# Four graph layers on one core: the third pass goes by rising tile count of its blocks, with each finished block's dense work inside it

## The chip, the cores and the metric

The kernel runs on one core of a Trainium2 chip. The metric is the device time in microseconds of one execution. Engines are named as in the profile: PE is TensorE's matmul, PEld its weight load, DVE VectorE, ACT ScalarE, POOL GpSimd, SP the sync engine, which issues DMAs and counts semaphores.

## The reference

A graph has 12500 nodes with 96 features and 200000 edges, sorted by their destination node. Four layers follow each other, and each is added to `x`:

```python
h = maximum(layernorm(x), 0); x = x + L0(h)   # sum of h[src] * edge_weight, then [h, sum] @ w.T + b
h = maximum(layernorm(x), 0); x = x + L1(h)   # sum of relu(h[src] + edge_attr @ We + be); h + sum; two products; batch norm; relu
h = maximum(layernorm(x), 0); x = x + L2(h)   # softmax aggregation, below
h = maximum(layernorm(x), 0); x = x + L3(h)   # attention over the edges, one head, and tanh
```

The third layer, which the change is about, is for each feature on its own:

```python
m = relu(feat[src]) + 1e-7
a = exp(m - max) / sum of exp(m - max) over the edges of dst
out = (feat + sum of a * m) @ W + b
```

The kernel leaves out the maximum: it sums `exp(m)` and `exp(m) * m` per destination and divides once at the end.

## The kernel before

**Tiles, blocks and steps.** Nodes lie in 98 blocks of 128 (node within the block = partition). Edges lie in 1563 tiles of 128 in the order of their destinations. A step is one tile with one block that it reaches; a tile over a block's border has two steps. There are 1660 steps, padded to 1664: 104 iterations of 16 (`RING`), and they run in the order of the blocks, so a block's steps follow each other.

**A pass.** Each layer has one pass over all steps. First the table of the layer (a row per node) is written to DRAM by SP, in seven chunks of 14 blocks (L428). POOL gathers the 128 rows of each tile's sources with an indirect DMA (L481), after `tab_wr` says that the table is written (L469 to L481), into a ring of 32 slots (64 in the last pass). PE multiplies a one-hot matrix of the step (`sel`, built by DVE from the destinations, L1095 or L1098) with the rows (L609), and DVE adds the result to the accumulator of the block (L1128). In the second pass the edge products are added to the rows first (L1113) and a relu follows (L791). In the third pass ACT makes `exp` of each gathered tile (L829), DVE the product (L1119), and PE sums both at once, 192 columns wide. The fourth pass (attention) has stages of its own over batches of 16 steps (L1215 to L1288).

**What sets the order.** Every engine runs its own program in order; semaphores join them. SP follows the tiles (`follow_tiles`): in groups of 4 it waits until they have landed (`gat`), raises `tiles_in`, stages the indices of later tiles, waits until the group before has been used (`used`), and raises `tiles_out`. ACT waits for `tiles_in` and raises `step_ready` for four steps (`follow_steps`). POOL waits for `tiles_out` every 4 tiles, and every 8 tiles for staged indices. `pipelined` runs stages with a lag each over all steps: one-hots are made two or three steps ahead of the adds. Tables on one partition each give the block of a step, its slot, the tile that it needs and the step that ends a tile (`block_of_step`, `slot32_of_step`, `t1_of_step`, `done_of_tile`); they are worked out in the set-up.

**Memory.** One buffer `R` of 3 x 96 x 98 words a partition holds `H` (last third), and in the first two thirds the accumulators: `A`, then `A2` with 192 words a block in the third pass. The set-up rows, the third pass's accumulators and the ring of the fourth pass (`ring3`) share these two thirds. `gathered` is the ring of the first three passes.

**Between the passes.** `dense(d)` takes block after block: ACT stages 96 columns, PE turns them, DVE copies, PE multiplies, DVE adds to `X`; layer norm for the next layer goes chunk by chunk. Between pass 3 and 4 there are two: first DVE inverts the sums of exp (L1036), POOL multiplies and adds `H` (L469, L471), `dense(2)` multiplies by `W3` and makes the layer norm, and then `dense(3)` multiplies by `w4x` (weights and both attention vectors), which gives the fourth table, `H3`, of 98 words a row. Before pass 3 batch norm and layer norm fill the gap: DVE scales each chunk (L982), ACT applies relu (L820), SP writes it. DVE clears both halves of the accumulators (L1132, L1133) while the table is written. Before pass 4 it clears `A3` (L1208) after a comparison over all steps (L1207).

## Time and profile before

| | us |
|---|---|
| median of 3 runs | 8741.13 (8738.39 to 8753.92) |
| the profiled execution | 8737.1 |
| its span | 8735.2 |
| busy: POOL, PE, DVE, ACT | 6051.6, 5832.4, 5575.1, 2209.7 |
| first and last start of a gather in passes 1 to 3 | 124.9 and 6400.2 |
| first and last start of a gather in pass 4 | 6680.5 and 8639.5 |

The span is the time from the first to the last instruction of the profiled execution. A timeline gives the start in us from the span's start, the duration, the engine, the line of the kernel, the output and input, and in brackets the idle time before with what ended it; "issue" is time in which the engine waited for nothing that the profile shows. A group has its busy us in total and mean ns of one after the bar, then the idle time before.

### The profile page before, as it was taken

To read this page: it belongs to the slowest core of one execution; us is meant where nothing else is said; L and a number is where in the kernel's file an instruction comes from. 1 tells how busy PE (TensorE), PEld (TensorE's weight loads), DVE (VectorE), ACT (ScalarE), POOL (GpSimd) and SP (SyncE) were. 2 spreads that over 40 slices of the span, in tenths; PEclk is the share of its full clock that TensorE was granted. 3 is DMA by queue.
4 is the path that set the end of the run, shared out by engine and by line. 5 is a ranking of instruction groups with operands and counts; after the bars stand their busy time and mean duration, and the time that the engine had idled before them with its cause. 6 is when DMAs were issued, how large, how long until landed. Compare 5 with 4: busy or idle time off the path is not lost.

```text
span 8735.2 us, 185344 instructions
## 1 busy us (share of the span) xinstructions
PE 5832.4 (67%) x18518; PEld 4010.2 (46%) x18519; DVE 5575.1 (64%) x21911; ACT 2209.7 (25%) x7658; POOL 6051.6 (69%) x6313
## 2 busy tenths in 40 slices
PE   3777777778665566556546666767755777777775
PEld 2444444446444444444424444434434555555554
DVE  5555555555666666666776666666676777777677
ACT  0000000001222222222333333333332333333334
POOL 4777777774577777777257777777743777777775
PEclk6555555555555555555655555555555555555555
DMA  6433333332333333333121111111102222222222
GB/s 106 97 96 95 95 95 96 95 95 69 73 82 81 81 81 82 81 81 82 23 48 40 40 40 40 40 40 40 40 13 53 70 69 69 69 69 70 68 70 62
DMA packets 950739, 597.11 MB, mean 68 GB/s; under 512 B 760095, under 2 KB 823103, under 8 KB 950688
## 3 DMA queue, kind: packets, MB, share of 16 engines
q0 software_dynamic: 200896, 311.00, 16.4%
q10 hardware_dynamic: 564918, 250.29, 10.9%
q1 hardware_dynamic: 184874, 35.32, 2.3%
q14 instruction: 42, 0.34, 0.0%
q8 instruction: 9, 0.15, 0.0%
HBM read 486.57 MB, written 109.40 MB: 68 GB/s over the span
## 4 chain that ended last, share of the span: by engine, by line
POOL 60%; issue 25%; DVE 5%; PE 4%; DMA 3%; POOLq 1%; DVEq 1%; ACT 1%; SPq 0%; ACTq 0%
POOL gathered_rows L481 47%; POOL R L481 13%; DMA R<-table,staged_index 2%; PE PS L557 1%; DVE R L1036 1%; PE PS L572 1%; DMA gathered_rows<-table,staged_index 0%; DVE ln_mean L962 0%; DVE ln_rstd L971 0%; POOLq L479 0%; PE PS L565 0%; PE PS L566 0%; DVE R L966 0%; PE PS L577 0%; PE PS L609 0%
## 5 line engine op out<-in xcount | busy, mean ns | idle before, releaser
L481 POOL DMA_INDIRECT gathered_rows<-table,staged_index x4689 | 4460.3, 951 | 1864.5 <-issue 1417.4
L609 PE MATMUL PS<-work 128*128 128x96 f32 (+1 forms) x6656 | 2539.5, 520 | 1510.5 <-ACT work L791 785.7
L609 PEld LDWEIGHTS PS<-work 128*128 128x128 f32 x6656 | 1622.8, 303 | 2427.2 <-DVE work L1119 1267.9
L1128 DVE TENSOR_TENSOR R<-R,PS 128x96 f32 (+1 forms) x4992 | 1432.7, 287 | 867.9 <-PE PS L609 745.6
L481 POOL DMA_INDIRECT R<-table,staged_index x1563 | 1483.8, 949 | 584.1 <-issue 451.7
L649 PE MATMUL PS<-gathered_rows,work 128*128 128x98 f32 x3328 | 1169.6, 471 | 474.2 <-ACT gathered_rows L881 395.2
L609 PE MATMUL PS<-gathered_rows,work 128*128 x3328 | 927.9, 431 | 478.6 <-ACTq L737 264.1
L1098 DVE TENSOR_SCALAR work<-iota,dst_in_block 128x128 f32<-128x128 f32 x3328 | 1036.0, 311 | 303.8 <-issue 294.3
L609 PEld LDWEIGHTS PS<-gathered_rows,work 128*128 128x128 f32 x3328 | 761.2, 312 | 986.9 <-issue 980.8
L649 PEld LDWEIGHTS PS<-gathered_rows,work 128*128 128x128 f32 x3328 | 855.8, 318 | 646.6 <-ACT gathered_rows L881 419.3
L1113 DVE TENSOR_TENSOR work<-gathered_rows,R 128x96 f32<-128x96 f32 x1664 | 434.1, 261 | 671.4 <-ACTq L737 635.2
L791 ACT ACTIVATE work<-work 128x96 f32<-128x96 f32 x1664 | 470.3, 283 | 1501.6 <-DVE work L1113 1455.5
L829 ACT ACTIVATE work<-gathered_rows,cols 128x96 f32 x1664 | 597.7, 372 | 955.5 <-DVE work L1098 813.3
L881 ACT ACTIVATE gathered_rows<-R,batch_columns 128x97 f32 x1664 | 609.0, 373 | 393.1 <-issue 384.5
L1095 DVE TENSOR_SCALAR work<-iota,dst_in_block,weight_of_step 128x128 f32<-128x128 f32 x1664 | 609.8, 372 | 139.0 <-issue 139.0
L1288 DVE SCALAR_TENSOR_TENSOR R<-R,batch_columns,PS 128x98 f32 x1664 | 513.7, 309 | 274.0 <-PE PS L649 265.6
L1119 DVE SCALAR_TENSOR_TENSOR work<-gathered_rows,work 128x96 f32<-128x96 f32 x1664 | 433.2, 260 | 354.8 <-ACT work L829 343.0
L594 PE MATMUL PS<-R 128*128 128x384 f32 x832 | 624.7, 853 | 21.5 <-DMA R<-in_eaT 20.2
L706 ACT COPY work<-R 128x96 f32 (+1 forms) x98 | 26.2, 267 | 2037.5 <-DVE R L1128 1995.0
L850 ACT COPY batch_columns<-R 128x1 f32 x1664 | 297.0, 179 | 828.5 <-issue 422.3
L1277 DVE TENSOR_SCALAR work<-iota,dst_in_block 128x128 f32<-128x128 f32 x1664 | 494.3, 297 | 0.2
L1215 DVE TENSOR_SCALAR work<-R,cols 128x128 bf16<-128x128 bf16 x1664 | 453.9, 274 | 28.9 <-DMA R<-dst_rows_of_step 15.0
(205 smaller groups left out, 4117.1 us busy)
## 6 DMA issues: line engine op xcount, KB each, us to landing
edge_products<-R ACTq DMA_DIRECT2D x416, 192.0 KB
R<-edge_products ACTq DMA_DIRECT2D x1664, 48.0 KB
gathered_rows<-table,staged_index POOLq DMA_INDIRECT x4689
R<-dst_rows_of_step ACTq DMA_DIRECT2D x208, 256.0 KB
R<-in_eaT ACTq DMA_DIRECT2D x416, 64.0 KB
R<-table,staged_index POOLq DMA_INDIRECT x1563
table<-R SPq DMA_DIRECT2D x21, 672.0 KB, 4.8
staged_index<-src_of_tile SPq DMA_DIRECT2D x784, 4.0 KB
```

Of the source, the lines that this page charges most:

```text
L481: pool.indirect_dma_start(ering[L][:, k, 0:W], None, tab[L], bass.IndirectOffsetOnAxis(ap=ib[:, k % COLS:k % COLS + 1], axis=0)).then_inc( ...
L594: pe.matmul(PS[:, 4 + q, 0:4 * D], eaq[:, q, :], wquad, start=True, stop=True).then_inc(ea_mm, 1)
L609: pe.matmul(PS[:, k % 4, 0:W], sel[:, k % 4, :], rhs, start=True, stop=True).then_inc(summed[L], 1)
L649: pe.matmul(PS[:, k % 4, 0:D + 2], sel[:, k % 4, :], scaled[:, k, :], start=True, stop=True).then_inc(summed[3], 1)
L791: act.activation(msg[:, k % 4, 0:D], pre[:, k % 4, 0:D], ACT.Relu).then_inc(msg_rdy, 1)
L829: act.activation(ewk[:, k % 4, 0:D], ering[2][:, bass.DynSlice(slot, 1), :].rearrange("p a f -> p (a f)"), ACT.Exp, bias=col[:, 3:4]).then ...
L881: act.activation(scaled[:, k, 0:D + 1], slot_rows(sregs[HALF:RING], k)[:, 0:D + 1], ACT.Copy, scale=pp[:, k // RING, k % RING:k % RING + 1 ...
L1095: dve.tensor_scalar(sel[:, k % 4, :], iota[:, :], dstl[:, bass.DynSlice(s, 1)], wst[:, bass.DynSlice(s, 1)], ALU.is_equal, ALU.mult).then_ ...
L1098: dve.tensor_scalar(sel[:, k % 4, :], iota[:, :], dstl[:, bass.DynSlice(s, 1)], None, ALU.is_equal).then_inc(sel_rdy, 1)
L1128: dve.tensor_tensor(ab, ab, PS[:, k % 4, 0:W], ALU.add).then_inc(added, 1)
L1277: dve.tensor_scalar(sel[:, k % 4, :], iota[:, :], dstl[:, bass.DynSlice(g * SPAN + k, 1)], None, ALU.is_equal).then_inc(sel_rdy, 1)
L1288: dve.scalar_tensor_tensor(out=ab, in0=ab, scalar=facB[:, k // RING, k % RING:k % RING + 1], in1=PS[:, k % 4, 0:D + 2], op0=ALU.mult, op1= ...
```

## The change

The third pass visits the blocks by rising number of their tiles, the last block at the end. Its order is worked out by DVE and PE in three pauses of pass 1, after iterations 24, 48 and 72 (`order_blocks`, `order_tiles`, `order_steps`: the rank of each block among 98, the place of each tile and step, and the tables of block, slot, tile and last step in that order). After pass 1 the sources are gathered again in the new order of tiles (13 gathers), turned by PE and copied by DVE, and stored as `src_by_size`. The row tables go to DRAM and are loaded ahead of pass 3, those of the old order ahead of pass 4.

The table of pass 3 holds exp and product, 192 words a row: `A2` is filled chunk by chunk before the pass by ACT and DVE and written from there. The ring of pass 3 has 16 slots of 192 words. PE sums the gathered rows directly.

A job is the dense work of one block for both layers: inverse, division, addition, turn, product, addition to `X`, mean, centring, square sum, reciprocal root (by Ln and Exp with one Newton step), turn with relu, product with `w4x`, scaling, and a table row of the fourth pass written by ACT. From iteration 11 on (`WAIT`), each iteration does the job that is 11 behind; 5 jobs follow after the last iteration. The fourth pass itself and its end are unchanged but for where `H` and the scores lie.

```diff
-SLOTS = (32, 32, 32, 64)
+SLOTS = (32, 32, 16, 64)
+WAIT = 11
...
+        TAILN = NB - (ITERS - WAIT)
...
+        def PAUSES(*fns):
+            return [(24 * (i + 1), fn) for i, fn in enumerate(fns)]
+
+        def with_jobs(eng, stages, load, jobs):
+            top, earliest = max(s[0] for s in stages), min(s[0] for s in stages)
...
+            def body(g, limit, depth):
+                for j in range(RING):
+                    issue(g, top + j, limit)
+                    for at, late, fn in jobs:
+                        if at == j and late <= depth:
+                            fn(g - late if isinstance(g, int) else g + (-late), None)
...
+            with eng.Fori(0, WAIT) as g:
+                body(g, STEPS, -1)
+            body(WAIT, STEPS, 0)
+            with eng.Fori(WAIT + 1, ITERS - 1) as g:
+                body(g, STEPS, 1)
+            body(ITERS - 1, RING, 1)
+            for at, late, fn in jobs:
+                if late:
+                    fn(ITERS - 1, None)
+            for at, late, fn in jobs:
+                for i in range(TAILN):
+                    fn(ITERS + i, i)
...
+                if L == 2:
+                    sp.wait_ge(added, 2 * (STEPS + 1))
+                    sp.wait_ge(s_rstored, 16 * 7)
+                    for i, t in enumerate((block_of_step, slot32_of_step, t1_of_step, done_of_tile)):
+                        sp.dma_start(t, rows_dram[i:i + 1, :]).then_inc(s_rloaded, 16)
+                    sp.wait_ge(s_idx, 32)
...
+            pool.wait_ge(s_dp, 5 + 3 * SCH)
+            pool.iota(count, pattern=[[1, SW]], base=0, channel_multiplier=0, allow_small_or_imprecise_dtypes=True).then_inc(s_io, 1)
             for L in range(4):
-                W = (D, D, D, D + 2)[L]
-                if L == 3:
-                    for c in range(CH):
-                        e, m = A2[:, cut(c), 0:D], A2[:, cut(c), D:2 * D]
-                        pool.wait_ge(dv_inv, (c + 1) * DU)
-                        pool.tensor_tensor(e, e, m, ALU.mult).then_inc(message, 1)
-                        pool.wait_ge(message, c + 1)
-                        pool.tensor_tensor(H[:, cut(c), :], H[:, cut(c), :], e, ALU.add).then_inc(dv_div, 1)
-                pool.wait_ge(tab_wr[L], 16 * CH)
+                W = (D, D, 2 * D, D + 2)[L]
+                if L == 1:
+                    pool.wait_ge(order_v, 13)
+                    for c in range(SCH):
+                        pool.indirect_dma_start(psrc[:, c, :].bitcast(I32), None, src, bass.IndirectOffsetOnAxis(ap=ti[:, c:c + 1], axis=0))\
+                            .then_inc(s_er, 16)
+                pool.wait_ge(tab_wr[L], 16 * CH if L < 3 else 16 * NB + 16)
...
+                    with_jobs(pe, [(0, sum_tile)], None, [
+                        (7, 0, lambda g, i: turn(0, g, i)), (10, 0, lambda g, i: project(0, g, i)),
+                        (15, 0, lambda g, i: turn(1, g, i)), (1, 1, lambda g, i: project(1, g, i))])
...
             for c in range(CH):
                 act.wait_ge(ln_scl, 2 * CH + c + 1)
-                act.activation(H[:, cut(c), :], H[:, cut(c), :], ACT.Relu).then_inc(tab_ready[2], 1)
+                link(act.activation(H[:, cut(c), :], H[:, cut(c), :], ACT.Relu))
+                act.activation(A2[:, cut(c), 0:D], H[:, cut(c), :], ACT.Exp, bias=col[:, 3:4]).then_inc(h_new, 1)
...
+            def deviation_root(g, i):
+                cols = job_place(i)[5]
+                act.wait_ge(jv, of_job(JV, "centred", g, i))
+                act.activation(job_place(i)[0], job_place(i)[1], ACT.Square, accum_out=cols[:, 7:8]).then_inc(ja, 1)
...
+            with_jobs(act, [(0, follow_steps(2))], None, [
+                (10, 0, lambda g, i: turned_copy(0, g, i)), (14, 0, deviation_root), (2, 1, lambda g, i: turned_copy(1, g, i)), (4, 1, place_rows)])
...
+                    with_jobs(dve, [(0, one_hot), (2, add)], load_by_size, [
+                        (4, 0, message_rows), (10, 0, norm_rows)])
...
+            lagged(CH, (0, lambda c: scale(2, c)), (2, exp_times))
+            dve.wait_ge(tab_wr[2], 16 * CH)
...
             steps(2)
-            dense(2)
-            dve.wait_ge(h_new, CH)
-            dense(3)
+            dve.wait_ge(s_rloaded, 16 * 7)
+            dve.wait_ge(ja, of_job(JA, "placed", ITERS, TAILN - 1))
...
-            dve.wait_ge(s_nbl, 16)
+            dve.wait_ge(s_nbl, 32)
             link(dve.tensor_scalar(wst[:, :], wst[:, :], col[:, 0:1], None, ALU.is_equal))
             link(dve.memset(A3[:, :, :], 0.0))
-            dve.wait_ge(s_lasts, 16)
```

New functions that it calls, in short: `message_rows` (DVE: reciprocal, product, sum with `H`), `turn` and `project` (PE: transpose, product with `w3` or `w4x`), `turned_copy` (ACT: copy or relu of the turned rows), `norm_rows` (DVE: addition to `X` with its sum, mean, centring), `deviation_root` (ACT: seven activations on one column but the first), `place_rows` (ACT: four scaled copies of a block's row, and the DMA of its table rows).

The third pause, on DVE (PE's `spread` makes the products; `wide` cuts a row of 1664 into four banks):

```diff
+            def order_steps():
+                ready(dve.tensor_scalar(reached[rows, :], count[rows, :], t_base[:, 1:2], None, ALU.is_ge))
+                after(12)
+                total = z.TILES + NB - 1
+                link(dve.tensor_tensor(wide(step_at), wide(count), bank(0, slice(0, P)), ALU.add))
+                link(dve.tensor_copy(step_at[:, total:SW], count[:, total:SW]))
+                dve.tensor_copy(natural_of_step, step_at[64:65, :])
+                ready(dve.tensor_scalar(ended[0:NB - 1, :], step_at[0:NB - 1, :], col[0:NB - 1, 2:3], None, ALU.is_gt))
+                after(13)
+                for p in (32, 96):
+                    q = slice(p, p + 1)
+                    link(dve.tensor_tensor(wide(step_at[q, :]), wide(step_at[q, :]), bank(0, q), ALU.subtract))
+                    link(dve.scalar_tensor_tensor(out=wide(step_at[q, :]), in0=wide(step_at[q, :]), scalar=least, in1=bank(4, q), op0=ALU.min, op1=ALU.subtract))
+                    link(dve.tensor_scalar(step_at[q, :], step_at[q, :], least, 0.0, ALU.min, ALU.max))
+                dve.tensor_copy(wide(step_at[0:1, :].bitcast(I32)), bank(0, slice(0, 1)))
```

## Rows read from the trace of the kernel before

**Rows 1.** From the page: chain of waits by engine, and one group of instructions.

```profile
POOL 60%; issue 25%; DVE 5%; PE 4%; DMA 3%; POOLq 1%; DVEq 1%; ACT 1%; SPq 0%; ACTq 0%
...
L850 ACT COPY batch_columns<-R 128x1 f32 x1664 | 297.0, 179 | 828.5 <-issue 422.3
```

**Rows 2.** Instructions of line 481 (gathers): ns min/median/max, first and last start; idle causes.

```profile
L481 POOL DMA_INDIRECT gathered_rows<-table,staged_index x4689: 938/944/8865, 124.9 to 6400.2; - x196
...
  SPq L415: 36.3, 114
```

**Rows 3.** Instructions of line 461 (gathers of 512-byte rows), same view.

```profile
L461 POOL DMA_INDIRECT R<-in_dst,tile_idx x13: 940/944/2122, 38.2 to 74.2; - x13
...
DMA to landing us min/median/max: 2.4/2.5/3.8
```

**Rows 4.** Timeline of POOL, start of pass 1: start us, duration us, instruction, idle before.

```profile
66.82 2.12 POOL L461 DMA_INDIRECT R<-in_dst,tile_idx  x1 [0.30 <-issue]
...
124.93 1.71 POOL L481 DMA_INDIRECT gathered_rows<-table,staged_index  x1 [48.57 <-DMA table<-R]
...
163.84 8.87 POOL L481 DMA_INDIRECT gathered_rows<-table,staged_index  x1 [0.30 <-issue]
```

**Rows 5.** Timeline of DVE, start of pass 1.

```profile
66.56 1.56 DVE L966 TENSOR_TENSOR R<-X,ln_mean 128x1344 f32<-128x1344 f32 x1
...
124.78 1.04 DVE L1002 TENSOR_SCALAR R<-R 128x1677 f32<-128x1677 f32 x1
...
142.64 0.15 DVE L1028 COPY w4x<-PS 96x2 f32<-96x2 f32 x1
...
163.91 7.90 DVE L1138 MEMSET R<- 128x9408 f32 x1 [21.05 <-issue]
```

**Rows 6.** Groups of POOL instructions, shapes apart: busy us, mean ns, idle before.

```profile
L445 POOL IOTA R<- 128x1664 f32 x1 | 1.5, 1512 | 0.0
```

**Rows 7.** Groups of DVE instructions, shapes apart.

```profile
L1106 DVE TENSOR_TENSOR R<-PS,R 128x384 f32<-128x384 f32 x416 | 231.9, 557 | 0.0
...
L1175 DVE RECIPROCAL bn_stats<-bn_stats 128x96 f32<-128x96 f32 x1 | 0.8, 752 | 0.3 <-ACT bn_stats L812 0.3
...
L1207 DVE TENSOR_SCALAR weight_of_step<-weight_of_step,cols 128x1664 f32<-128x1664 f32 x1 | 1.1, 1086 | 0.0
```

**Rows 8.** Chain of waits in order of time, in the set-up before pass 1.

```profile
29.04 5.49 PE PS L508 x8
```

**Rows 9.** Timeline of POOL, start of pass 2.

```profile
2253.75 0.94 POOL L481 DMA_INDIRECT gathered_rows<-table,staged_index  x1 [162.46 <-DMA table<-R]
```

**Rows 10.** Timeline of DVE, start of pass 2.

```profile
2248.42 5.06 DVE L1136 COPY R<-R 128x9408 f32<-128x9408 f32 x1 [1.52 <-ACT R L692]
```

**Rows 11.** Timeline of all engines, start of pass 3.

```profile
4414.15 10.37 DVE L982 TENSOR_TENSOR R<-R,ln_rstd 128x1344 f32<-128x1344 f32 x7
4415.74 10.13 ACT L820 ACTIVATE R<-R 128x1344 f32<-128x1344 f32 x7 [2.49 <-DVE R L982]
...
4436.23 7.90 DVE L1133 MEMSET R<- 128x9408 f32 x1 [1.91 <-issue]
4436.24 8.78 POOL L481 DMA_INDIRECT gathered_rows<-table,staged_index  x1 [223.85 <-DMA table<-R]
```

**Rows 12.** Busy time in one stretch; the last three numbers: PE clock, DMA share, GB/s.

```profile
4417.00:4425.00 8.00, 0.00 (x0) 0.00 (x0) 7.52 (x6) 7.13 (x7) 0.00 (x0) 0.50 1.03 260
```

**Rows 13.** Timeline of all engines, end of pass 3.

```profile
6399.21 0.64 ACT L829 ACTIVATE work<-gathered_rows,cols 128x96 f32 x2 [1.90 <-SPq L407]
...
6400.17 0.94 POOL L481 DMA_INDIRECT gathered_rows<-table,staged_index  x1 [0.30 <-issue]
...
6410.95 0.35 DVE L1128 TENSOR_TENSOR R<-R,PS 128x192 f32 x1 [0.21 <-DVE R L1128]
```

**Rows 14.** Timeline of POOL, start of pass 4.

```profile
6680.52 0.98 POOL L481 DMA_INDIRECT R<-table,staged_index  x1 [107.98 <-DMA table<-R]
```

**Rows 15.** Timeline of DVE, start of pass 4.

```profile
6677.69 8.06 DVE L1208 MEMSET R<- 128x9604 f32 x1 [2.07 <-issue]
```

More of the change, by code:

```diff
@@ L333, in chunk_loop, with pipelined @@
                 fn(CH - 1)
[L335 removed]
+        def pipelined(eng, *stages, load=None, pauses=()):
             top = max(s[0] for s in stages)
@@ L354, in pipelined @@
                 issue(0, i, STEPS)
-            with eng.Fori(0, ITERS - 1) as g:
-                for j in range(RING):
-                    issue(g, top + j, STEPS)
+            first = 0
+            for last, pause in [*pauses, (ITERS - 1, None)]:
+                with eng.Fori(first, last) as g:
+                    for j in range(RING):
+                        issue(g, top + j, STEPS)
+                if pause is not None:
+                    pause()
+                first = last
             for j in range(RING):
@@ L359, in pipelined, with of_job @@
                 issue(ITERS - 1, top + j, RING)
+        JV = {"message": ("inverse", "weighted", "input"), "norm": ("sum", "mean", "centred")}
+        JP = {"turn1": ("turn1",), "product1": ("product1",), "turn2": ("turn2",), "product2": ("product2",)}
+        JA = {"copy1": ("copy1",), "root": ("square", "log", "guess", "half", "again", "ratio", "root"), "relu2": ("relu2",), "rows": ("placed",)}
+        def of_job(order, name, g, i):
+            total = sum(len(o) for o in order.values())
+            before = 0
+            for stage in order.values():
+                if name in stage:
+                    break
+                before += len(stage)
+            at = stage.index(name) + 1
+            if i is None:
+                return g * total + (before + at - total * WAIT)
+            return total * (ITERS - WAIT) + TAILN * before + i * len(stage) + at
```

474 lines of the change are left out of this document (359 added, 115 removed).

## The prediction

> **What bounds the kernel now.** The chain of waits comes first: POOL holds 60% of the span and "issue" another 25% [rows 1]. The lines of the chain are then read by line, and one line of POOL, the gather of line 481, is nearly all of it: 4689 of them in passes 1 to 3 with a median of 944 ns [rows 2]. A gather is followed by 0.30 us of issue (the 114 idle times that a wait for released slots ends total 36.3 us, so that they too are 0.3 us each [rows 2]). One gather costs 1.2485 us and a pass of 1563 costs 1951 us, whatever the other engines do. All four passes run at that pace. So only two kinds of time count: time in which POOL has nothing to gather (start of pass 1 and the three gaps between passes), and time by which its gathers are lengthened. The gap before pass 4 is the largest: the last gather of pass 3 starts at 6400.17 and ends at 6401.1 [rows 13], the first of pass 4 starts at 6680.52 [rows 14]: 279.4 us, filled by two dense parts in a row.
>
> **What lengthens a gather.** At the start of pass 1 a gather of 163.84 takes 8.87 us [rows 4] beside a memset of DVE from 163.91 to 171.81 [rows 5]: it ends 0.9 us after the memset, as if begun again. The same happens at 4436.24 (8.78 us) beside the memset of 4436.23 [rows 11]. Shorter blocks: 1.71 us at 124.93 [rows 4] beside a tensor_scalar of 1677 columns [rows 5]. But the memset from 6677.69 to 6685.75 [rows 15] leaves the gather of 6680.52 at 0.98 us [rows 14]. What differs is that this memset was already running when POOL started; I take it that a long DVE instruction that starts while POOL gathers blocks it.
>
> **1. The gap before pass 4 (removed work).** The dense parts of blocks now run inside pass 3 as jobs, one per 16 steps; 5 of 98 are left for after it (98 - (104 - 11)). The last add now comes 9.8 us + 0.35 after the last gather (6401.1 to 6411.3, [rows 13]); I keep 9 us, since each step loses its exp and product. The tail, stage by stage, each for all five: DVE ten small memsets, 2.5 us (estimate); message rows with a reciprocal of 0.75 us [rows 7], two operations of 0.26 and a register load of about 0.5, 1.95 us each; the norm rows 1.4 us each. The first centred row is there at 2.5 + 9.7 + 1.4 = 13.6 us after the last add. Then ScalarE is the chain: seven activations, small ones of 0.18 us [rows 1], with five waits on itself, 2.4 us a job, to 25.6; the five relu copies, 2 us, to 27.6; placing rows (four activations, a register load, a DMA issue), 2.1 us each, to 38.1; the last table write lands after 2.5 [rows 3], and POOL starts 0.8 later. 9 + 41.4 = 50 us from the last gather. Then DVE starts its preparations of pass 4 with POOL already gathering: the tensor_scalar of 1.09 us [rows 7] and the memset of 8.06 us [rows 15], which before ran ahead of POOL. I price both in full, 9 us; below, it costs nothing, as before. Gap 60 us instead of 279.4: **-219 us** (gap from 38, with ScalarE at half my cost and no block, to 85, with table loads and register loads twice my cost: -241 to -194).
>
> **2. Pass 3's own pace.** Its rows are 768 bytes instead of 384. Gathers of 512-byte rows have the same minimum and median, 940 and 944 ns [rows 3], as those of 384 bytes, 938 and 944 [rows 2]: POOL pays by row, not by byte. I take 0. Below nothing there is no reason to go; above, if a row needed two entries, 1563 x 0.944 = +1475. The ring shrinks from 32 to 16 slots. From rows 13: ScalarE sees a group of four tiles 1.9 us after its last gather ended; four sums are some 3 us of PE (estimate); SP releases a group once the next one has landed, 4 x 1.25 + 1.9 = 6.9 us after. POOL wants it 12 gathers after, 15.3 us. Slack 8.4 us. A job holds ScalarE at most 2.4 us between two groups 5 us apart, and DVE about 2: hidden, 0. Queued behind ScalarE's waiting job are the group signals, behind PE's turn and product the next sums, and behind DVE's norm rows the adds; all of them wait for POOL's data anyway. If the cover is gone, each of the 93 iterations with a job can cost: 0 to +90 us.
>
> **3. The start of pass 3.** Before: DVE scales 7 chunks from 4414.15 in 10.37 us, ScalarE's relu follows at 1.45 us a chunk, POOL starts at 4436.24 [rows 11]. Now ScalarE does relu and exp, 2.8 us a chunk after a table load of 1.3: done at 4415.7 + 1.3 + 19.6 = 4436.6; DVE's last product at 4438.3. The table is 128 x 98 x 768 bytes = 9.63 MB. The writes of before ran at 260 GB/s with the DMA engines full [rows 12], at 384 bytes a piece. At that rate 37 us from the first product (4422), 4459; at the same time per piece, 18.5, but then the last chunk sets it, 4444. I take 330 GB/s, 29 us, and with the wait POOL starts at 4453: +17 (+8 to +25). Second, DVE may clear the accumulators only when the table is written, since it was made there: two memsets of 7.9 us with 1.91 of issue ahead of each ([rows 11] show one), all beside POOL. By 21.4 us after the start POOL has done 4 gathers instead of 17: 16.3 us lost where 7.8 were lost before, +8 (-8 if none blocks). **+25** (0 to +33).
>
> One rule of the Trainium skill speaks against my blocks (SBUF — State Buffer, section Who interferes with whom): operations with at most one SBUF input outside the two-port modes don't contend with GpSimd, and tensor_tensor isn't expected to stall descriptor generation. The trace disagrees in both: the two memsets above, and a gather at 66.82 takes 2.12 us [rows 4] beside the tensor_tensor of 66.56 [rows 5]. By the rule the sum would be 25 us lower at the two starts; I keep it as a rival.
>
> **4. The start of pass 1.** POOL first waits for the last of the set-up on DVE, the copy of 142.64 [rows 5], then makes an iota of 1.51 us [rows 6], as `count` lies where set-up rows lay. First gather at 144.8 instead of 124.93 [rows 4]: 19.9. Before, 1.5 us of blocking lay in these 20 us. The ring of 32 did not run full before the memset of 163.91 blocked POOL either way, so the lead was real. **+18.4** (+16 to +20).
>
> **5. The pauses in pass 1** (after iterations 24, 48, 72). Lengths: the first has some 50 DVE operations of 0.25 us and nine turns to PE, 20 us; the second 21; the third: two comparisons at 1.09 [rows 7], 16 bf16 products of 416 columns at a quarter of the fp32 pair's 1.37 us [rows 8], 5.6, then four more, 2; six reads of 1664 columns from PSUM at 1.45 ns a column (L1106 in [rows 7]), 2.4 each; six one-row operations at 1.0 (1.09 as bound [rows 7]): 31. The ring of 32 covers, by the count of part 2, 28 gathers (35.3 us) less the 4.9 from a group's last gather to its sums: 30 us; the staged indices 27 to 37: +3 (0 to +14). And the wide SBUF operations, 13 us in all, each block POOL for what is left of it: +8 (+3 to +13). **+11.**
>
> **6. The start of pass 2.** The 13 gathers of reordered sources, 16 us, lie in the dense part (162 us of POOL idle [rows 9]): 0. The conversion, 13 turns and 13 copies after it, some 6 us, push DVE's copy of 5.06 us from 2248.42 [rows 10] to beside POOL's first gathers at 2253.75 [rows 9]: **+4.5** (0 to +6). Rows stored and loaded by ScalarE and SP lie in idle time of theirs: 0.
>
> **Sum.** -219 + 0 + 25 + 18 + 11 + 5 = -160. The profiled execution took 8737.1 us: 8577. The median of the runs is 4.0 above it (8741.1): **8581 us**, 1.8% less.
>
> **Rivals.**
> (a) The skill's rule holds: neither memsets nor tensor_tensor block. Parts 1 and 3 lose 9 and 16 us, part 5 some 4: 8552. For it: the gather of 6680.52; against it: two gathers of over 8.7 us.
> (b) The ring of 16 is too short with the jobs in it: say 1 us per iteration, 93 us: 8674. For it: the chain DVE, PE, ScalarE, PE, DVE, ScalarE lies in queues that also release tiles. Against it: 8.4 us of slack.
> (c) Slower than before: a gather of 768-byte rows costs POOL more. Place: each of 1563 gathers of pass 3; it decides from 160 / 1563 = 102 ns each, 11%. With two entries a row, 8581 + 1475 = 10056. Against it: a third more bytes (384 to 512) cost nothing at all; for it: no gather of the trace has rows above 512 bytes.
> (d) The change doesn't do what it says: the jobs fall behind and a larger rest stays for the tail. The counts are fixed by the program, so only the waits could do it; at 2x my tail it is 8631.
>
> **Chances.** Forecast 0.66 (8540 to 8620 on its own), (a) 0.10, (b) 0.12, (c) 0.09, (d) 0.03. Parts at their ends give 8737 - 241 + 16 + 3 + 0 + 0 = 8515 below (and 4 for the median) and 8737 - 194 + 20 + 27 + 6 + 33 = 8629 above without (b). The range for 8 in 10 is 8530 to 8655: it cuts (c), half of (b) and the far low end. A measurement here tells 0.2%, 17 us, from no change. Faster: all but (c) and the far part of (b), 0.88; same 0.02; slower 0.10.
>
> **What would show it.** The gap from last gather of pass 3 to first of pass 4 near 60 us; median gather in pass 3 of 944 ns; POOL's first gather of pass 1 at 145, of pass 3 some 17 us later against the end of pass 2; two long gathers there; no waits of POOL for slots over 0.3 us in pass 3, and at most some us of them after iteration 72 of pass 1. A pace over 1.25 us per gather in pass 3, or a gap over 85 us, makes it wrong.

## The result, and the profile after

The changed kernel takes 8553.7 us, median of 4 runs (8547.4 to 8558.3), against 8741.5 beside it; ratio 0.9782, 95% interval 0.9765 to 0.9799. Forecast were 8581 us with 8530 to 8655 for 8 in 10: the time is in the range, 27 us under the point. The profiled execution has a span of 8550.6 us, 184.6 less than before.

From the page of the changed kernel: the chain of waits, and the two groups of gathers (busy us, mean ns, idle time before).

```profile
POOL 54%; issue 27%; PE 6%; DVE 5%; DMA 4%; DVEq 2%; POOLq 1%; ACT 1%; SPq 0%; ACTq 0%
...
L586 POOL DMA_INDIRECT gathered_rows<-table,staged_index x4689 | 4467.4, 953 | 1814.9 <-issue 1393.9
...
L586 POOL DMA_INDIRECT R<-table,staged_index x1563 | 1487.3, 952 | 524.0 <-issue 461.1
```

POOL's line of gathers still makes the chain, as in [rows 1]; no other engine has taken its place. Instructions of that line, in the view of [rows 2]:

```profile
L586 POOL DMA_INDIRECT gathered_rows<-table,staged_index x4689: 940/944/9482, 144.4 to 6442.0; - x196
L586 POOL DMA_INDIRECT R<-table,staged_index x1563: 940/944/1355, 6490.8 to 8453.3; - x196
...
  SPq L511: 49.1, 161
```

Waits for slots are still 0.3 us each (49.1 over 161). The first row mixes three passes; pass 3 alone, from 4500 to 6390 us, before (rows of 384 bytes) and after (768 bytes):

```profile
L481 POOL DMA_INDIRECT gathered_rows<-table,staged_index x1510: 940/944/1034, 4499.1 to 6388.9; - x189
L586 POOL DMA_INDIRECT gathered_rows<-table,staged_index x1510: 942/946/1032, 4500.2 to 6389.5; - x189
```

A row of twice the bytes costs 2 ns a gather, some 3 us over a pass that as a whole is no longer (+0.1, below). The timeline of POOL has the milestones (start, duration, idle before):

```profile
142.71 1.52 POOL L569 IOTA R<- 128x1664 f32 x1 [66.75 <-DVE w4x L1235]
144.39 0.96 POOL L586 DMA_INDIRECT gathered_rows<-table,staged_index  x1 [0.15 <-issue]
...
156.88 9.31 POOL L586 DMA_INDIRECT gathered_rows<-table,staged_index  x1 [0.30 <-issue]
...
2276.59 3.24 POOL L586 DMA_INDIRECT gathered_rows<-table,staged_index  x1 [144.91 <-DMA table<-R]
...
4477.93 0.94 POOL L586 DMA_INDIRECT gathered_rows<-table,staged_index  x1 [241.97 <-DMA table<-R]
...
4489.18 9.48 POOL L586 DMA_INDIRECT gathered_rows<-table,staged_index  x1 [0.30 <-issue]
...
6441.98 0.95 POOL L586 DMA_INDIRECT gathered_rows<-table,staged_index  x1 [0.30 <-issue]
6490.81 0.94 POOL L586 DMA_INDIRECT R<-table,staged_index  x1 [47.89 <-DMA table<-gathered_rows]
...
6493.31 1.35 POOL L586 DMA_INDIRECT R<-table,staged_index  x1 [0.30 <-issue]
...
6496.22 0.95 POOL L586 DMA_INDIRECT R<-table,staged_index  x1 [0.30 <-issue]
```

The write of the table in one stretch, in the view of [rows 12] (the last three numbers are PE clock, DMA share, GB/s):

```profile
4446.00:4477.00 31.00, 0.00 (x0) 0.00 (x0) 14.39 (x10) 15.02 (x12) 0.00 (x0) 0.50 1.00 311
```

Against [rows 4, 9, 11, 13, 14] the milestones give, in us of span: the start of pass 1 +17.2 (first gather 144.39 instead of 124.93, less 2.3 of blocks and a slot wait that were longer before; the distance from the kernel before stays between 17.1 and 17.4 up to iteration 48), the pauses +6.8, the start of pass 2 -0.5, the write ahead of pass 3 +18.1 (241.97 instead of 223.85), pass 3 +0.1 (1965.0 from its first gather to its last), the gap before pass 4 -231.5 (47.9 instead of 279.4), pass 4 +3.4, the end +1.7. The sum is -184.7.

And the timeline of DVE, at the two clears that block a gather (157.40 and 4489.87) and two that don't (4480.06 and 6495.92):

```profile
157.40 7.90 DVE L1328 MEMSET R<- 128x9408 f32 x1 [14.69 <-issue]
165.22 0.67 DVE L1292 TENSOR_SCALAR work<-iota,dst_in_block,weight_of_step 128x128 f32<-128x128 f32 x3
...
4480.06 7.90 DVE L1322 MEMSET R<- 128x9408 f32 x1 [2.02 <-issue]
4489.87 7.90 DVE L1323 MEMSET R<- 128x9408 f32 x1 [1.91 <-issue]
4497.68 0.55 DVE L1295 TENSOR_SCALAR work<-iota,dst_in_block 128x128 f32<-128x128 f32 x3
...
6495.92 8.06 DVE L1566 MEMSET R<- 128x9604 f32 x1 [2.07 <-issue]
```

My rule was that a long DVE instruction that starts while POOL gathers blocks it. The clear of 4480.06 starts 2 us after POOL's first gather and lengthens none; the next one, of the same size, blocks for 8.5 us. What differs is what stands behind each in DVE's queue: another clear there, a one-hot (a tensor_scalar of 128 columns) here, with no wait between. The clear of pass 4 (6495.92, and [rows 15] before) has a wait behind it and blocks nothing; that of [rows 5] has a one-hot behind it. So the new theory, which the next runs test: the instruction directly behind the clear claims what GpSimd needs while the clear still runs.

### The profile page after: what moved, and what is told of

Read it like the earlier page. It is cut to its first block, busy times and chain, and to the rows that moved or that the text cites. A ratio compares the mean times of both kernels' runs of the same rounds, so it can differ in the third digit from the quotient of the medians.

```text
span 8550.6 us, 180776 instructions
## 1 busy us (share of the span) xinstructions
PE 5583.6 (65%) x18593; PEld 4057.0 (47%) x18594; DVE 5253.9 (61%) x20462; ACT 1757.7 (21%) x7045; POOL 6028.9 (71%) x6313
## 4 chain that ended last, share of the span: by engine, by line
POOL 54%; issue 27%; PE 6%; DVE 5%; DMA 4%; DVEq 2%; POOLq 1%; ACT 1%; SPq 0%; ACTq 0%
POOL gathered_rows L586 41%; POOL R L586 13%; PE PS L707 3%; DMA gathered_rows<-table,staged_index 2%; DMA R<-table,staged_index 2%; DVEq L1283 1%; DVEq L1275 1%; PE PS L695 0%; PE PS L662 0%; POOLq L584 0%; DVE R L1359 0%; PE PS L670 0%; DVE work L1295 0%; POOL R L566 0%; PE PS L671 0%
## 5 line engine op out<-in xcount | busy, mean ns | idle before, releaser
L707 PE MATMUL PS<-gathered_rows,work 128*128 x6656 | 2083.7, 464 | 1315.8 <-DVE work L1295 576.9
L707 PEld LDWEIGHTS PS<-gathered_rows,work 128*128 128x128 f32 x6656 | 1573.4, 298 | 2105.9 <-issue 2081.7
L707 PE MATMUL PS<-work 128*128 128x96 f32 x3328 | 1169.1, 475 | 801.5 <-ACT work L964 798.4
L707 PEld LDWEIGHTS PS<-work 128*128 128x128 f32 x3328 | 834.3, 311 | 1136.5 <-ACT work L964 1093.4
L1295 DVE TENSOR_SCALAR work<-iota,dst_in_block 128x128 f32<-128x128 f32 x3328 | 998.3, 300 | 400.5 <-issue 390.4
L762 PEld LDWEIGHTS PS<-gathered_rows,work 128*128 128x128 f32 x3328 | 853.1, 317 | 509.9 <-ACT gathered_rows L1087 265.3
L1634 DVE TENSOR_SCALAR work<-iota,dst_in_block 128x128 f32<-128x128 f32 x1664 | 490.0, 294 | 0.0
L736 PE MATMUL PS<-ad_split,work 128*128 x1664 | 330.2, 199 | 149.8 <-DVE work L1572 124.3
L736 PEld LDWEIGHTS PS<-ad_split,work 128*128 128x128 bf16 x1664 | 239.7, 144 | 261.7 <-issue 234.5
```

Of the source, the lines that this page charges most:

```text
L707: pe.matmul(PS[:, k % 4, 0:W], sel[:, k % 4, :], rhs, start=True, stop=True).then_inc(summed[L], 1)
L736: pe.matmul(PS[:, 4 + k // RING, o:o + 3], selT[:, k % 4, :], adS[:, bass.DynSlice(b, 1), :].rearrange("p a f -> p (a f)"), start=True, st ...
L762: pe.matmul(PS[:, k % 4, 0:D + 2], sel[:, k % 4, :], scaled[:, k, :], start=True, stop=True).then_inc(summed[3], 1)
L1295: dve.tensor_scalar(sel[:, k % 4, :], iota[:, :], dstl[:, bass.DynSlice(s, 1)], None, ALU.is_equal).then_inc(sel_rdy, 1)
L1634: dve.tensor_scalar(sel[:, k % 4, :], iota[:, :], dstl[:, bass.DynSlice(g * SPAN + k, 1)], None, ALU.is_equal).then_inc(sel_rdy, 1)
```

## Experiments on the blocks

**A wait between clear and one-hot** (passes 1 and 3):

```diff
     dve.memset(acc[:, :, D:2 * D], 0.0).then_inc(added, 1)      # pass 3, second clear
+    dve.wait_ge(added, add_base)
...
     dve.memset(acc, 0.0).then_inc(added, 1)                     # pass 1
+    dve.wait_ge(added, add_base)
```

> The changed kernel with one edit: VectorE waits for the end of the accumulator's clear, ahead of pass 1 and ahead of pass 3, before it is given the first one-hot. The clears themselves stay, at the same places, beside running gathers. Theory A: a clear blocks the gather beside it only because the one-hot that is queued directly behind it already holds what GpSimd needs; with the wait between them both gathers (9.31 us at 156.88 and 9.48 us at 4489.18 in the changed kernel) take 0.95 us, as beside the first of pass 3's two clears, and the time falls by 8.4 + 8.5 = about 17 us, to 8537. Theory B (the prediction's view): any large clear that starts while GpSimd gathers blocks it for its length; both gathers stay at 9.3 to 9.5 us and the time is the same, 8554.

Measured: 8545.2 us (4 runs), ratio to before 0.9773 (0.9756 to 0.9789). Its timelines of POOL and then DVE, at the same two places:

```profile
158.38 0.94 POOL L586 DMA_INDIRECT gathered_rows<-table,staged_index  x1 [0.30 <-issue]
...
4493.91 0.95 POOL L586 DMA_INDIRECT gathered_rows<-table,staged_index  x1 [0.30 <-issue]
4500.82 0.94 POOL L586 DMA_INDIRECT gathered_rows<-table,staged_index  x1 [5.97 <-SPq L511]
```

```profile
159.17 7.90 DVE L1329 MEMSET R<- 128x9408 f32 x1 [16.21 <-issue]
...
4487.09 7.90 DVE L1323 MEMSET R<- 128x9408 f32 x1 [1.91 <-issue]
```

Both blocks are gone, so theory A has the mechanism, and B falls. The time fell by 8.5 and not by 17. In pass 3 DVE is busy with clears until 4495, no step runs, and POOL fills its 16 slots and waits 5.97 us at 4500.82: the block had hidden a shortage of slots, which I had not counted, and pass 3 gained 4.7 us instead of 8.5. Another 4.7 went into a gap before pass 3 of 246.7 us instead of 242.0; over the kernels here with this table it lies between 241.0 and 246.8, and what sets it in one run is open.

**One small instruction between them and no wait:**

```diff
     dve.memset(acc[:, :, D:2 * D], 0.0).then_inc(added, 1)
+    dve.memset(col[:, 7:8], 1.5)
...
     dve.memset(acc, 0.0).then_inc(added, 1)
+    dve.memset(col[:, 3:4], SOFT_EPS)
```

> The changed kernel with one edit: a memset of one column stands between each accumulator's clear and the first one-hot, with no wait. Theory A (only the instruction directly behind a running one claims the access that GpSimd needs): the large clears lengthen no gather, the two gathers take under 1.5 us, and the time falls by about 17 us to 8537. Theory A2 (the claim comes from anything queued, not from the next one alone) and theory B (any large clear blocks): both gathers stay at 9.3 to 9.5 us, the time at 8554.

Measured: 8533.8 us (one run); no gather beside the clears above 0.96 us, and 4.25 us of slot wait in pass 3. With one small instruction between them the one-hot no longer blocks: only the instruction directly behind counts. (Of the fall of 20 us, 14 are these: 8.4 in pass 1 and 5.5 in pass 3; 5 are a gap before pass 2 that was shorter in this run.)

**Which instruction claims it**, tried with operations of one column:

```diff
     dve.memset(acc[:, :, 0:D], NO_EDGE)
+    dve.tensor_scalar(st2[:, 1:2], st1[:, 0:1], 1.0, None, ALU.mult)
     dve.memset(acc[:, :, D:2 * D], 0.0).then_inc(added, 1)
+    dve.tensor_copy(st2[:, 2:3], st1[:, 0:1])
+    dve.wait_ge(added, add_base)
...
     dve.memset(acc, 0.0).then_inc(added, 1)
+    dve.tensor_tensor(st2[:, 0:1], st1[:, 0:1], st1[:, 1:2], ALU.add)
+    dve.wait_ge(added, add_base)
```

> The changed kernel with one operation of one column on SBUF directly behind each large clear: a tensor_tensor behind that of pass 1, a tensor_scalar between the two of pass 3, a tensor_copy behind the second of pass 3; VectorE waits for the clear's end ahead of the one-hots of passes 1 and 3. Theory A (whatever stands directly behind a clear and reads SBUF in one of these three ways claims the access while the clear still runs, whatever its size): the gathers beside all three clears take 8.5 to 9.5 us, also the one beside pass 3's first clear, which took 0.95 before; time 8550 to 8562. Theory A2 (only tensor_scalar claims it): the gathers beside pass 1's clear and pass 3's second take 0.95 us, only the one beside the first clear of pass 3 is long; time 8537 to 8550. Theory C (the size of the operation behind decides, and one column is nothing): no long gather at all, 8535 to 8545.

Measured: 8548.6 us (one run). No gather is long beside any of the three clears; DVE's timeline there:

```profile
157.57 7.90 DVE L1331 MEMSET R<- 128x9408 f32 x1 [13.87 <-issue]
165.38 0.10 DVE L1332 TENSOR_TENSOR ln_rstd<-ln_mean 128x1 f32<-128x1 f32 x1
...
4478.30 7.90 DVE L1322 MEMSET R<- 128x9408 f32 x1 [2.03 <-issue]
4486.11 0.10 DVE L1323 TENSOR_SCALAR ln_rstd<-ln_mean 128x1 f32<-128x1 f32 x1
4488.12 7.90 DVE L1324 MEMSET R<- 128x9408 f32 x1 [1.91 <-issue]
```

Theory C of that run holds in what it says of the gathers (its time, 8535 to 8545, missed by 4 us: the slot wait came back with 6.0 us and the table's write took 4 us more). A tensor_scalar of 128 columns claims the access, one of 1 column doesn't. The two differ in one thing more: the one-hot compares with a scalar that it reads per partition, the small one multiplies by a constant. So the width is the likely cause and not shown by itself; widths between, and a wide tensor_copy or tensor_tensor, were not tried either.

By the Trainium skill (SBUF — State Buffer, section Who interferes with whom) a two-port operation holds the shared pair and GpSimd then blocks for its length. By the Trainium skill (VectorE: DVE Perf Modes, section Mode 2×_2P) tensor_scalar and copy are such operations where the outermost dimension larger than one is even, or odd and the same in source and destination. The one-hot of 128 columns meets that, and the long gathers agree; whether one column meets the second half no run here shows. In these runs the hold began well before the one-hot itself: the gather of 4489.18 should have ended at 4490.1, 7.6 us before the one-hot's start at 4497.68, and didn't.

## Experiments on the start of pass 1 and on the pauses

**The iota behind the first gathers:**

```diff
-            pool.wait_ge(s_dp, 5 + 3 * SCH)
-            pool.iota(count, ...)
...
                         pool.indirect_dma_start(ering[L][:, k % SLOTS[L], 0:W], ...)
+                        if L == 0 and isinstance(g, int) and g == 0 and k == 31:
+                            pool.wait_ge(s_dp, 5 + 3 * SCH)
+                            pool.iota(natural, ...)
```

> The changed kernel with one edit: GpSimd's wait for the index work and its iota of 1.52 us stand behind the first 32 gathers of pass 1 and no longer ahead of them. Theory A: the first gather starts near 126 us and no longer at 144.39, every later milestone of GpSimd moves forward by 18.2 - 1.5 = 16.7 us, since GpSimd's queue sets the end of each pass, and the time is 8537. Theory B: the lead is lost again, because the first steps of pass 1 start no earlier (the index work on VectorE ends at 157 us) and the ring of 32 slots is full by then; start of pass 2 stays at 2276.6 and the time at 8554.

Measured: 8537.5 us (4 runs), ratio 0.9767 (0.9751 to 0.9783): -16.2, with the first gather at 124.12. That is theory A: the lead was real, as the forecast's part 4 had it.

**The three pauses next to each other:**

```diff
-            return [(24 * (i + 1), fn) for i, fn in enumerate(fns)]
+            return [(24 + i, fn) for i, fn in enumerate(fns)]
```

> The changed kernel with one edit: the three pieces of the ordering work stand behind iterations 24, 25 and 26 of pass 1 and no longer behind 24, 48 and 72. They hold VectorE 19.6, 19.6 and 27.5 us, 66.7 us in all, with one iteration of 16 steps (20 us) between two. Theory A (the ring of 32 slots covers each pause by itself, about 28 us of it: 40 us of slots less two groups of four at 5 us and the landing): with too little time between them to catch up, GpSimd stalls for 10 to 40 us in all, to be seen as waits for SyncE's freeing of slots near 520 to 600 us, and the time is 8565 to 8595. Theory B (the ring has far more cover, or VectorE catches up a whole pause within one iteration): no stall, time within 5 us of 8554.

Measured: 8570.8 us (one run), +17. POOL's timeline:

```profile
671.80 0.94 POOL L586 DMA_INDIRECT gathered_rows<-table,staged_index  x1 [5.74 <-SPq L511]
...
716.47 0.94 POOL L586 DMA_INDIRECT gathered_rows<-table,staged_index  x1 [24.60 <-SPq L511]
```

29.7 us of slot waits (5.74 + 24.60, less 0.3 each), in theory A's 10 to 40, though later than the place that I named. So the ring covers a pause of 27.5 us standing alone, as the changed kernel has no such wait. Pass 1 is 25.2 us longer here, and that is what the spacing of 24 iterations is worth; the time grew by 17 only, chiefly because pass 4, which the edit doesn't touch, came out 5.4 us shorter in this run.

## Experiments on pass 3's ring

**ScalarE held longer in each job**, by 12 and by 30 activations:

```diff
                 act.wait_ge(jv, of_job(JV, "centred", g, i))
+                if i is None:
+                    for r in range(12):          # 30 in the second kernel
+                        act.activation(job_place(i)[0], job_place(i)[1], ACT.Square).then_inc(held, 1)
+                        act.wait_ge(held, g * 12 + (r + 1 - 12 * WAIT))
```

> The changed kernel, where ScalarE is held longer in each of the 93 jobs inside pass 3: 12 more activations of 96 columns ahead of the root, each waiting for the one before, some 0.4 us each, 4 to 6 us a job. Theory A (the prediction's count: a slot comes back 6.9 us after its group's last gather and is wanted 15.3 us after it, slack 8.4 us): the hold is covered, no wait of GpSimd for slots over 0.3 us, pass 3 stays at 1965 us, time 8554 +-5. Theory B (rival (b) of the prediction, the ring is nearly used up by the jobs as they are): each job costs 3 to 5 us, 93 of them 280 to 460, time 8830 to 9010.

> As the run with 12 more activations in each of the 93 jobs of pass 3, but with 30, some 10 to 14 us a job. Theory A (slack 8.4 us): the hold is longer than the slack by 2 to 6 us, GpSimd waits for slots once per iteration, pass 3 is 190 to 560 us longer, time 8740 to 9110. Theory C (ScalarE's signals are not in the loop that returns slots, or the ring covers a whole iteration of 20 us): no wait, time 8554 +-5.

Measured: 8620.3 and 9144.9 us (one run each). The two lines are ScalarE's timeline of one job, first with 12, then with 30 activations, then the waits of POOL in pass 3 with 30 (us in total, times, longest):

```profile
5001.68 3.74 ACT L1011 ACTIVATE work<-work 128x96 f32<-128x96 f32 x12 [4.45 <-DVE work L1380]
```

```profile
5013.58 9.40 ACT L1011 ACTIVATE work<-work 128x96 f32<-128x96 f32 x30 [4.84 <-DVE work L1380]
```

```profile
POOL gathered_rows L587 <- SPq L512: 635.5, 201, 8.7
```

Pass 3 grew by 69.1 us with the hold of 3.74, and by 579.0 with 9.40: 0.74 and 6.23 us for each of 93 jobs on average. Both give about the same slack: 3.74 - 0.74 = 3.0, and 9.40 - 6.23 = 3.2. The forecast had counted 8.4 with a job of 2.4 inside it, so 6.0 left. So in the first run both theories fail (A had 0, B 280 us and more); theory A of the second names the right wait, and its 190 to 560 us lie below the 579.

**A ring of 8:**

```diff
-SLOTS = (32, 32, 16, 64)
+SLOTS = (32, 32, 8, 64)
```

> The changed kernel with 8 slots and no longer 16 for the gathered rows of pass 3; nothing else changes. Theory A (a group of slots comes back 6.9 us after its last gather; with 8 slots it is wanted 4 gathers after, 5.3 us): GpSimd waits 1.6 us in each group of four, 391 groups, +625 us, time near 9180 (8950 to 9400). Theory B (a slot comes back much sooner than I counted, so that even 8 would do): 8554 +-10, and the slack of the ring of 16 is far above 8.4 us.

Measured: 10085.2 us (one run), outside both theories: 1532 us more than with 16 slots, where theory A had 625. POOL's timeline, the last gather of one group of four and the first of the next:

```profile
5008.67 0.95 POOL L586 DMA_INDIRECT gathered_rows<-table,staged_index  x1 [0.31 <-issue]
5015.23 0.94 POOL L586 DMA_INDIRECT gathered_rows<-table,staged_index  x1 [5.61 <-SPq L511]
```

Pass 3 takes 3497.5 us, +1532.5, or 3.9 us for each group of four. SP releases a group only when the next one has landed, so with 8 slots one group is under way at a time: the release comes some 3.9 us after that next group's last gather (5.6 in the lines above), where I had taken the 1.9 us of landing alone. I put the 2.0 us between down to SP's and POOL's part of the hand-over, which no line here separates. With them the slack of the ring of 16 is 15.3 - 8.9 - 2.1 (the job) = 4.3 us; of the last 1.2 to the measured 3.1 I have no row.

## The table alone, and what a longer program does

**The table part without the rest**, in the kernel before: exp and product per node, rows of 192 words, 16 slots; natural order, dense parts after the pass.

```diff
-SLOTS = (32, 32, 32, 64)
+SLOTS = (32, 32, 16, 64)
...
-            pipelined(act, (0, follow_steps(2)), (0, exponent))
+            pipelined(act, (0, follow_steps(2)))
...
-            for c in range(CH):
-                scale(2, c)
+            lagged(CH, (0, lambda c: scale(2, c)), (2, exp_times))
+            dve.wait_ge(tab_wr[2], 16 * CH)
             steps(2)
```

> The kernel before with the table part of the change alone: exp and product are made per node ahead of pass 3, its table has rows of 192 words, the ring 16 slots, ScalarE's exp and VectorE's product per step are gone; the order of steps stays natural, and the dense work of the two last layers stays between passes 3 and 4. Theory A: the wider table's write costs 18 us at the start of pass 3 (gap 223.9 to 242), the two clears now stand beside GpSimd but only the second blocks it, as one did before (0 to 2 us), the pace of pass 3 stays at 1965 us, the gap before pass 4 at 279; time 8741 + 19 = 8760, ratio 1.002. Theory B (the prediction's sum for these parts, both clears block): +25, 8766. Theory C: what the exp and product per step cost before was hidden only in part, and the table alone pays: under 8741.

Measured: 8763.9 us (10 runs, 8747.5 to 8766.1) against 8742.9 beside it, ratio 1.0017 (1.0007 to 1.0026). The profiled execution took 8755.9, and its span is 18.9 longer than before. The gap before pass 3 is 241.9 (+18.1), pass 3 takes 1962.7 (its block 9.85 us instead of 8.78), the gap before pass 4 278.2. The trace is that of theory A, with one block and not two; the times, 8760 and 8766, would not tell it from theory B. The table costs 18 us and buys nothing by itself. The 230 us come with the jobs. Whether they need the table, or the order by tile count whose making costs 17 and 7 us in pass 1, no run shows: none has the jobs without them.

**Three edits together**: the late iota, a small memset behind the clear of pass 1, and pass 3's clears in seven pieces.

```diff
-                    dve.memset(acc[:, :, 0:D], NO_EDGE)
-                    dve.memset(acc[:, :, D:2 * D], 0.0).then_inc(added, 1)
+                    for c in range(CH):
+                        dve.wait_ge(ee_in[c], 16 * ITERS + 16)   # piece c of the table is written
+                        dve.memset(acc[:, cut(c), 0:D], NO_EDGE)
+                        ins = dve.memset(acc[:, cut(c), D:2 * D], 0.0)
+                    ins.then_inc(added, 1)
+                    dve.memset(col[:, 7:8], 1.5)
...
-            dve.wait_ge(tab_wr[2], 16 * CH)
```

> The changed kernel with three edits together: GpSimd's wait and iota stand behind the first 32 gathers of pass 1 (measured alone: the first gather of pass 1 at 124.1 and no longer at 144.4); a memset of one column stands behind the clear of pass 1, so that the one-hot is not directly behind it (measured: gather of 9.31 us gone); and pass 3's accumulators are cleared in seven pieces, each when its piece of the table has been written, with a memset of one column behind the last. Theory A: -16.7 at the start of pass 1, -8.4 at its clear, and in pass 3 neither a block (9.48 us) nor the wait for slots of 4 to 6 us that took its place where only the block was gone, since all but the last piece is cleared while the write still runs: -8.5; in all -33.6, time 8520 (8512 to 8530). Theory B: clearing beside the write slows the write or the pieces still block: pass 3 gives nothing, 8528 to 8537.

Measured: 8564.2 us (5 runs), ratio 0.9796 (0.9782 to 0.9809), slower than the changed kernel and outside both theories. What they said of pass 3 came as in A: 1955.6 us, -9.4, with no block and no slot wait. But pass 4 took 1976.9 instead of 1963.4, and the tail behind its last gather 63.3 instead of 39.4, though nothing of pass 4 was edited. The groups of DVE instructions name the place, the first instruction in the loop of pass 4. Before, after, and with three edits:

```profile
L1215 DVE TENSOR_SCALAR work<-R,cols 128x128 bf16<-128x128 bf16 x1664 | 453.9, 274 | 28.9 <-DMA R<-dst_rows_of_step 15.0 <-issue 13.2 <-PE PS L623 0.5
```

```profile
L1572 DVE TENSOR_SCALAR work<-R,cols 128x128 bf16<-128x128 bf16 x1664 | 464.4, 280 | 157.1 <-issue 141.7 <-DMA R<-dst_rows_of_step 8.4 <-PE PS L736 0.6
```

```profile
L1582 DVE TENSOR_SCALAR work<-R,cols 128x128 bf16<-128x128 bf16 x1664 | 455.5, 275 | 270.7 <-issue 253.5 <-DMA R<-dst_rows_of_step 8.4 <-PE PS L742 6.4
```

DVE stands still at the head of each of 49 rounds, waiting for nothing that the trace shows: 0.3 us before, 2.9 after, 5.2 here. The next run tests the length of the program alone.

**Padding**: 14 memsets of one column, where DVE idles for the table's write (the kernel with three edits runs 17 instructions more than the changed one).

```diff
+            for i in range(14):
+                dve.memset(st1[:, i:i + 1], 0.0)
             dve.wait_ge(tab_wr[2], 16 * CH)
```

> The changed kernel with 14 memsets of one column on VectorE ahead of its wait for pass 3's table, where it idles for 16 us: as many instructions as the kernel with three edits has more than the changed one, and nothing else of it. Theory A (where VectorE's loop of pass 4 comes to lie in its program decides how long it stands at the head of each round): VectorE idles 5.2 us by issue ahead of the first one-hot of each of the 49 rounds of pass 4's loop, some 254 us in all, where the changed kernel has 2.9 and 142 and the kernel before 0.3 and 13; pass 4 takes 1977 us and no longer 1963, the last gather is followed by 63 us and no longer 39 ahead of the final bias, time 8591. Theory B (the longer pass 4 of the kernel with three edits came from its edits themselves): 142 us, 1963 and 39, time 8554.

Measured: 8580.5 us (one run), +27. Its group of DVE:

```profile
L1574 DVE TENSOR_SCALAR work<-R,cols 128x128 bf16<-128x128 bf16 x1664 | 457.1, 276 | 261.2 <-issue 243.5 <-DMA R<-dst_rows_of_step 9.1 <-PE PS L736 6.1
```

POOL's first instruction behind the last gather, with padding and then in the changed kernel:

```profile
8521.69 3.01 POOL L591 TENSOR_TENSOR R<-R,bn_rows 128x1344 f32<-128x1344 f32 x1 [63.23 <-ACT R L1102]
```

```profile
8493.64 3.01 POOL L591 TENSOR_TENSOR R<-R,bn_rows 128x1344 f32<-128x1344 f32 x1 [39.44 <-ACT R L1102]
```

Theory A, but for pass 4 itself (1966.9, not 1977). Where the loop lies in DVE's program decides, by 24 us at the end alone. Up to 2.9 us a round the ring of 64 hides it: the table-alone kernel has 138 us of these waits and a pass 4 of 1960.1, as before.

The view of DMA from 6700 to 8500 us, inside pass 4, has a queue for instructions (packets, MB, share). Before, after, and padded:

```profile
q14 instruction: 8, 0.07, 0.0%
```

```profile
q14 instruction: 233, 1.91, 0.3%
```

```profile
q14 instruction: 231, 1.89, 0.3%
```

The kernel with the table alone has 236 there, that with three edits 232. So the first step, from 0.3 to 2.9 us a round, comes together with code being loaded again in every round, some five packets. The second, from 2.9 to about 5, doesn't load more, and its cause stays open; nor does the view say for which engine the packets are. By the Trainium skill (Advanced Engine Details and Errata, section ISA Cache) an engine's instruction cache has two lines of 256 instructions each. That a loop which comes to reach over one line more must load code in every round is my inference from it; the packets of the first step agree.

**The two edits that add little code:** late iota, and a small memset behind the clears.

> The changed kernel with the two edits that worked alone, and without the clears in pieces: GpSimd's wait and iota behind the first 32 gathers of pass 1, and a memset of one column behind the clear of pass 1 and behind pass 3's second clear. Theory A: the first gather of pass 1 at 124 to 125; there the ring of 32 now fills during the unblocked clear (a wait of about 7 us instead of a block of 9, as the kernel with three edits showed), so the second edit gives 2 us there and 4 us in pass 3; pass 4 and the tail as in the changed kernel (1963 and 39.4 us), since VectorE's program is only 2 instructions longer: 8537 - 6 = 8531 (8524 to 8540). Theory B: pass 4 and the tail are lengthened as in the kernel with three edits (1976.9 and 63.3 us): 8560 or more.

Measured: 8528.5 us (5 runs, 8523.4 to 8537.3), ratio 0.9763 (0.9749 to 0.9776), theory A: 25 us under the changed kernel, tail 39.1. The slots run full in both passes (4.36 and 4.26 us of wait). It is the fastest kernel of this case.

## Why the prediction was right, and where it was off

- **What bounds the kernel** held: only POOL's idle time and its lengthened gathers count, and the terms of the result are all of these two kinds.
- **Part 1**, -219, measured -231.5, with 0.4 us for one lengthened gather behind it. The tail was well sized: last add 10.5 us after the last gather (9 forecast), 37.4 from there to POOL (41.4 forecast), a root of 2.1 us a job (2.4) and placed rows of 2.04 (2.1). What failed is the step "I price both in full, 9 us": the clear of pass 4 (6495.92) has a wait behind it, and by the rule found here blocks nothing: the gathers beside it take 0.94 to 0.95 us.
- **Part 2**, 0, measured +0.1. Rows of 768 bytes cost POOL 2 ns a gather, and the pace of the pass is the same; rivals (b) and (c) did not come. The slack behind the 0 was mis-sized, 3.1 us where 6.0 were counted, most of it because the hand-over of slots takes 3.9 us and not 1.9. It held by half the margin that I believed in.
- **Part 3**, +25, measured +18.1. The write is right in size (+18.1 for +17; 9.63 MB at 311 GB/s over its 31 us, 330 assumed). The step that failed is again the blocking rule: of two clears beside POOL one blocks, as one did before, so 0 where +8 stood.
- **Part 4**, +18.4, measured +17.2: the kernel before had lost 1.5 us to a slot wait right behind its clear (1.80 us idle at 175.75), which the forecast didn't see and the changed kernel doesn't have. Putting the iota behind the first gathers gave 16.2 back.
- **Part 5**, +11, measured +6.8. The pauses took 19.6, 19.6 and 27.5 us (20, 21, 31), none outran the ring (0 where +3 stood), and ten gathers were lengthened by 6.4 us together (8).
- **Part 6**, +4.5, measured -0.5. The conversion and its 13 copies took 4.4 us, and DVE's copy of 5.05 us beside POOL's first gather cost it 2.3 (a one-hot stands directly behind the copy, so that which of the two blocked isn't separated). Against it the gap came out shorter. Over the twelve kernels with these 13 gathers, POOL's idle time behind them and ahead of pass 2 scatters from 139.9 to 147.5 (144.9 in the changed kernel), so the sign of this term is not known.
- **Not forecast:** +3.4 in pass 4 and +1.7 at the end. The gathers of pass 4 have a mean of 952 ns (949 before); the cause stays open.
- **The sum.** In the order of the parts the misses are -12.5, +0.1, -6.9, -1.2, -4.2, -5.0 and +5.1: -24.6 in all. They nearly all go one way, so that the forecast was in range by the size of its main term and not by errors that cancel. The blocking rule is in the two largest; the sign "two long gathers" at the start of pass 3 failed with it.
- **Rival (a)** named 8552, and the time came within 2 us of it, but not by its mechanism: it let no clear and no tensor_tensor block. Two clears did, by 8.4 and 8.5 us, and the trace after has the gather of 2.12 us (at 66.42) beside a tensor_tensor (66.17 to 67.73) again; behind that one stand a wait and a reduction, no tensor_scalar. It was near because the blocks were fewer than I took and the tail shorter. What the prediction drew from the Trainium skill (SBUF — State Buffer, section Who interferes with whom) holds for the memset itself, against which the forecast had read the trace; that tensor_tensor leaves descriptor generation alone, which it marks as inferred, does not hold here.

## What to carry to other kernels

Where one engine's queue sets the time, write the sum in its milestones alone: starts, gaps and lengthened instructions; work moved under its queue is then free as long as the ring between them has slack, and that slack is measured by holding an engine on purpose, not by adding up latencies. Removing a block uncovers the next limit just behind it: about half of the 8.5 us in pass 3 went into a wait for slots. After any edit look at the issue waits at the heads of long loops elsewhere in the program, for there a few instructions more can cost as much as the edit brings.

## What the hardware showed that I had not expected

- In these runs a GpSimd gather beside a memset of 7.9 us is blocked only when a tensor_scalar of 128 columns stands directly behind the memset; with a wait, another memset, or an operation of one column there, the gathers take 0.94 to 0.96 us.
- The same loop, at other places of VectorE's program, stands still at its head for 0.3, 2.9 or about 5 us a round (3.5 in the kernel with the one-column operations); 14 added instructions cost 27 us.
- GpSimd's gather of 128 rows takes 0.944 us for rows of 384, 392 and 512 bytes, and 0.946 for 768.
